# Leaky ReLU of the block MLP: where the bias is added and what the two engines hand each other

### Which function is being tuned?

```python
def _L1_attn_ref(x, ...):
    ...
    m = fwd + bwd                      # two Mamba directions
    mu = jnp.mean(m, axis=-1, keepdims=True)
    var = jnp.mean(jnp.square(m - mu), axis=-1, keepdims=True)
    h = (m - mu) / jnp.sqrt(var + 1e-05) * ln_g + ln_b
    p = jax.nn.leaky_relu(h @ w1.T + b1, negative_slope=0.01) @ w2.T + b2
    return m + p
```

### Which lines change?

ACT now writes 0.01 x (value + bias) to hid, with a scaled copy of the bias, b1s. DVE takes the larger of PSUM value + bias and hid, so DVE reads ps_f and hid where it read hid twice. As DVE now reads ps_f too, PE waits for DVE's use of block f-2 (act_ready) before it writes that PSUM buffer again, not for ACT's (hid_ready). b1s is made once, ahead of the stage's loop.

```diff
+    b1s = sb("b1s", [P, FB])
...
                     for f in range(FB):
-                        pe.wait_ge(hid_ready, ONE + i * FB + f + 1)
+                        pe.wait_ge(act_ready, ONE + i * FB + f + 1)
                         for k in range(2):
                             last = pe.matmul(ps_f[:, f % 2, :], w1[:, k, f * P:(f + 1) * P], ht[:, j, k, :], start=(k == 0), stop=(k == 1))
                         last.then_inc(f_ready, 1)
...
-                def biased(f):
+                def hundredth(f):
                     act.wait_ge(f_ready, ONE + i * FB + f + 1)
                     act.wait_ge(act_ready, ONE + i * FB + f + 1)
-                    act.activation(hid[:, f % 2, :], ps_f[:, f % 2, :], ACT.Identity, bias=b1[:, f:f + 1]).then_inc(hid_ready, 1)
+                    act.activation(hid[:, f % 2, :], ps_f[:, f % 2, :], ACT.Identity, scale=0.01, bias=b1s[:, f:f + 1]).then_inc(hid_ready, 1)
...
+            act.wait_ge(small_bias, ONE + 1)
             run(act, step)
...
-                        dve.scalar_tensor_tensor(pt[:, f, :], hid[:, f % 2, :], 0.01, hid[:, f % 2, :], ALU.mult, ALU.max).then_inc(act_ready, 1)
+                        dve.scalar_tensor_tensor(pt[:, f, :], ps_f[:, f % 2, :], b1[:, f:f + 1], hid[:, f % 2, :], ALU.add, ALU.max).then_inc(act_ready, 1)
...
             for t, v in ((t2_ready, 4), (hid_ready, 2), (act_ready, 2)):
                 dve.sem_inc(t, v)
+            dve.wait_ge(w_loaded, ONE + 16 * N_MLP_W)
+            dve.tensor_scalar(b1s[:, :], b1[:, :], 0.01, None, ALU.mult).then_inc(small_bias, 1)
```

More of the change, by code:

```diff
@@ L1675, in mlp_phase @@
     h_normed, x_normed, turned, turned_copied = (sem(n) for n in ("h_normed", "x_normed", "turned", "turned_copied"))
+    small_bias = sem("small_bias")
     f_ready, hid_ready, act_ready, y_ready, t2_ready = (sem(n) for n in ("f_ready", "hid_ready", "act_ready", "y_ready", "t2_ready"))
@@ L1842, in step @@
                 q = 1 - j
-                def biased(f):
+                def hundredth(f):
                     act.wait_ge(f_ready, ONE + i * FB + f + 1)
                     act.wait_ge(act_ready, ONE + i * FB + f + 1)
-                    act.activation(hid[:, f % 2, :], ps_f[:, f % 2, :], ACT.Identity, bias=b1[:, f:f + 1]).then_inc(hid_ready, 1)
+                    act.activation(hid[:, f % 2, :], ps_f[:, f % 2, :], ACT.Identity, scale=0.01, bias=b1s[:, f:f + 1]).then_inc(hid_ready, 1)
                 if has(i, "b"):
-                    biased(0)
-                    biased(1)
+                    hundredth(0)
+                    hundredth(1)
                 act.wait_ge(var_ready, ONE + i + 2)
@@ L1854, in step @@
                 if has(i, "b"):
-                    biased(2)
-                    biased(3)
+                    hundredth(2)
+                    hundredth(3)
                 if has(i, "a"):
```

### What did one profiled run look like?

How to read it: one execution, slowest core, us unless ns; L and a number is a source line. 1 busy time by engine, 2 the same in 40 slices (tenths; PEclk the granted TensorE clock), 3 DMA queues, 4 the chain that set the end, 5 groups by cost and what they waited for, 6 DMA issues and landing times. The chain is left out here.

```text
span 7396.2 us, 168489 instructions
## 1 busy us (share of the span) xinstructions
PE 6294.4 (85%) x57540; PEld 4374.4 (59%) x57540; DVE 6136.6 (83%) x8266; ACT 4533.7 (61%) x6735; POOL 6095.1 (82%) x4049
## 2 busy tenths in 40 slices
PE   8799999999999848888888888888888887683996
PEld 6667777677777624555555555555555555453885
DVE  5488988898899739999999999999999999572663
ACT  2278888888888626666666666666666665221332
POOL 3489999999999619999999999999999998334665
PEclk9899999999999868989988989989998897896998
DMA  2411011001100241122122122122122211442223
GB/s 82 111 27 26 6 26 26 20 13 26 26 6 13 78 165 64 61 76 73 55 76 72 56 77 77 54 74 78 59 67 77 67 61 44 137 142 96 79 78 108
DMA packets 245185, 473.21 MB, mean 64 GB/s; under 512 B 89052, under 2 KB 150168, under 8 KB 223600
## 3 DMA queue, kind: packets, MB, share of 16 engines
q1 hardware_dynamic: 227696, 426.13, 18.3%
q10 hardware_dynamic: 10880, 25.28, 0.9%
q0 software_dynamic: 6144, 15.93, 0.7%
HBM read 344.15 MB, written 107.23 MB: 61 GB/s over the span
## 5 line engine op out<-in xcount | busy, mean ns | idle before, releaser
L1587 DVE TENSOR_TENSOR_SCAN hh<-mb_ps_da,state,hh 128x512 f32<-128x512 f32 x2016 | 2455.4, 1272 | 81.3 <-POOL hh L1510 58.5
L1510 POOL TENSOR_TENSOR hh<-dtx,bb 128x1024 f32<-128x1024 f32 x1024 | 2402.4, 2371 | 125.6 <-PE mb_ps_y L1214 117.1
L704 POOL TENSOR_TENSOR p_lo<-p_turned 128x512 bf16<-128x512 f32 x2048 | 2055.5, 1039 | 133.7 <-ACT p_turned L681 78.8
L1378 ACT ACTIVATE mb_ps_da<-dt,amat 128x512 f32<-128x512 f32 x2016 | 1374.2, 686 | 1017.2 <-DVE hh L1587 1004.2
L1214 PEld LDWEIGHTS mb_ps_y<-ident,hh 128*128 128x128 f32 x8192 | 1003.7, 149 | 720.4 <-issue 340.3
L1214 PE MATMUL mb_ps_y<-ident,hh 128*128 128x128 f32 x8192 | 1154.1, 288 | 276.9 <-POOL hh L1516 224.4
L718 DVE TENSOR_SCALAR_CACHE_REDUCE prob<-ps_s 128x1024 f32<-128x1024 f32 x1024 | 1246.3, 1217 | 62.5 <-PE ps_s L609 62.5
L675 ACT ACTIVATE prob<-prob,nmx 128x1024 f32<-128x1024 f32 x1024 | 1171.3, 1144 | 19.2 <-DVE nmx L723 19.2
L1594 DVE TENSOR_TENSOR hh<-hh,mb_ps_c 128x1024 f32<-128x1024 f32 x768 | 925.5, 1205 | 120.5 <-PE mb_ps_c L1201 119.9
L681 ACT ACTIVATE p_turned<-ps_t 128x512 f32<-128x512 f32 x1280 | 737.0, 597 | 362.4 <-PE ps_t L622 362.2
L634 PE MATMUL ps_o<-v,p_turned 128*128 128x129 bf16 x8192 | 876.3, 223 | 7.1 <-issue 4.5
(11 more groups left out here) (247 smaller groups left out, 8476.0 us busy)
## 6 DMA issues: line engine op xcount, KB each, us to landing
bb<-mb_bc SPq DMA_DIRECT2D x128, 1024.0 KB, 4.7
cc<-mb_bc SPq DMA_DIRECT2D x256, 256.0 KB, 3.2
mb_u<-u SPq DMA_DIRECT2D x32, 512.0 KB, 4.5
m_dirs<-dtx SPq DMA_DIRECT2D x32, 512.0 KB, 8.3
ex_w<-in_L_ffn_w SPq DMA_DIRECT2D x16, 1024.0 KB, 7.4
xbuf<-ml_zero SPq DMA_DIRECT2D x16, 645.0 KB, 7.5
ex_xr<-xbuf SPq DMA_DIRECT2D x40, 258.0 KB, 2.8
ybuf<-ex_ys SPq DMA_DIRECT2D x40, 256.0 KB, 2.2
```

Of the source, the lines that this page charges most:

```text
L704: pool.tensor_tensor(lo[:, k, ms, :], pt[:, k, ms, :], hi_view[:, k, ms, 1::2], ALU.subtract).then_inc(lo_ready, 1)
L1378: act.activation(decay(s, q, e), dt[:, j, blk, :], ACT.Exp, scale=amat[:, j, blk, r % S:r % S + 1]).then_inc(da_ready, 1)
L1510: pool.tensor_tensor(hh[:, r % RING], dtx[:, j, half(r // S)], bb[:, r % S, :].unsqueeze(1).broadcast_to([P, HK, CH]), ALU.mult).then_inc( ...
L1587: dve.tensor_tensor_scan(h, a, h, state[:, s.j, q % S, blk:blk + 1], ALU.mult, ALU.add).then_inc(scanned, 1)
```

### How long did it take before?

| | |
|---|---|
| time, median of 3 runs | 7408.8 us (7406.42 to 7416.18) |
| the profiled execution, its own time | 7398.29 us |
| its span in the profile | 7396.2 us |
| busy over the span: PE / DVE / POOL / ACT | 85% / 83% / 82% / 61% |
| the MLP stage in the trace, first and last leaky ReLU | 6335.8 to 6673.2 us |

### What happened to the run time?

Change in run time: -0.67%.

The changed kernel takes 7354.2 us (7349.3 to 7356.3) where the kernel before takes 7407.6 us: a ratio of 0.9933, with a 95% interval of 0.9921 to 0.9944, so 53 us faster. On a second chip both were timed again, 7345.3 against 7393.7 us: a ratio of 0.9933 again (0.9916 to 0.9949), 48 us. The profiled execution of the changed kernel took 7349.3 us, with a span of 7347.5 us; between the two profiled spans lie 48.7 us.

A forecast was written before the change was run, and what follows sets the result against it. The prediction took PE's chunk loop to bound the MLP stage, held by DVE at the last leaky ReLU. From 7407.6 us, -33 us of waits and +5 us of hand-over, given as about -27, led to 7382 us, range 7370 to 7398.

The forecast's parts named there:

- Where the loop was held: MLP stage: DVE holds PE's chunk loop only at the last leaky ReLU, where waits for pt sum to 32.8 us.
- The speed of the new operation: Leaky ReLU with one PSUM operand: about 0.7 us each time, where the old one took a median of 1.53 us.
- The sum: MLP stage: -33 us for PE's waits for pt, +5 us for the PSUM buffer held longer, about -27 us.
- The chunk it was read from: One MLP chunk on the timeline before: PE done with logits at 6499.67, then waiting 1.26 us for pt.
- The price of the hand-over: Hidden layer, block 2: PE loses 0.2 to 0.4 us a chunk to the PSUM buffer held longer, 3 to 6 us in all.
- The way to a slower kernel: DVE late to block 0, hidden products of blocks 2 and 3 queue: 56 us less 33, 7432 us; chance of slower 0.04.

### Why the direction was right and the size was not

**The main cause.** Of the gain of 53 us (ratio 0.9933, interval 0.9921 to 0.9944), the 42.7 us in the MLP stage come from VectorE no longer waiting for GpSimd. With both inputs in SBUF, each of the 33 leaky ReLUs that started during one of GpSimd's additions ended 0.55 us after that addition, so it took up to 2.84 us instead of 0.69; with one input in PSUM all 64 take 0.75 us. With GpSimd's two skip additions of each chunk left out (the result then lacks m and the bias b2), and VectorE's operands as they were, the MLP stage takes 286.7 us; with the change it takes 289.8, and before it took 332.5.

**Where the loop was held: right.** The prediction said that VectorE holds TensorE's loop at the last leaky ReLU. TensorE's waits there fell from 32.8 to 3.1 us over the stage, 29.7 us for a forecast of nearly 33.

**The speed of the new operation: right.** The prediction put it at about 0.7 us by the example of a Mamba operation with one PSUM input that kept its speed beside a busy GpSimd. That was argued from one mean, 1205 ns; the trace before bears it out, as all 768 of these operations took 1194 to 1224 ns. The new operation took 749 to 753 ns, also in the middle of a GpSimd addition. The Trainium skill, "SBUF — State Buffer", section "SBUF: two separate sides", says that a GpSimd operation that reads SBUF and a VectorE operation with two SBUF inputs take a shared pair of ports as "an exclusive lock, not a bandwidth split", so that the second to start is blocked until the first is done. The trace agrees: a leaky ReLU that started 0.39 us after a GpSimd addition of 2.67 us took 2.83 us and ended 0.55 us after it.

**The sum: the step that failed.** It took each wait of TensorE at its own length, -33 us in all, added 5 us for the PSUM buffer held longer, and left TensorE's clock at what it was, without a reason. (As written, -33 + 5 is -28, not -27.) But in the kernel before, the long waits brought the granted clock down: in a chunk with a wait of 3.76 us it was 0.87, and the second product behind that wait took 10.14 us instead of 7.17. Over the stage the clock rose from 0.94 to 1.00 with the change, and the second product fell from 129.3 to 114.7 us. Those 14.6 us were missing from the sum. Its two terms alone came to -29.7 + 2.7 = -27.0 us, just the forecast, but by luck: both terms were put too large, by about 3 and 2 us. When the changed kernel was given three needless VectorE operations ahead of the last leaky ReLU of each chunk, with no conflict on GpSimd's side, waits of that size came back (3.35 us in most chunks), the clock fell to 0.90 and the second product rose to 146.0 us; with one such operation and waits of about 1.1 us the clock stayed at 0.99 and the product at 116.1 us. The Trainium skill, "TensorE: Matmul & The Clock Gate", Part 1, says that the engine's clock has two levels, 1.2 and 2.4 GHz, and that the lower is the default, which activity lifts. The trace agrees in that the longest matmul of the second product took 792 ns and the median one 380, near the ratio of 2.4 to 1.2 GHz.

**The chunk it was read from.** The prediction was read from one chunk with a wait of 1.26 us and a clock of 1.00, one of the good ones. The average wait, 32.8 us over 15, was 2.2 us, and the longest 4.0: the numbers themselves said that other chunks were worse. All five chunks with a wait of 3.5 us or more ran at a lower clock, and so did two with waits of 1.97 and 1.43 us that came right behind one of the five; these seven were 22 to 26 us long instead of 20.5.

**The price of the hand-over: right in kind, smaller in size.** It was put at 0.2 to 0.4 us a chunk, 3 to 6 us in all, as VectorE ends block 0 just when TensorE wants its buffer again. The first product grew by 0.12 to 0.21 us a chunk, 2.7 us over the stage with 0.45 of it in the first chunk, which ran at a clock of 0.84 in both kernels. The way to a slower kernel, VectorE coming late to block 0 so that blocks 2 and 3 queue behind it, did not happen. With the new hand-over alone and VectorE's inputs as before, the ratio is 0.9994 (0.9984 to 1.0005): even then no cost shows, as 18.1 us of TensorE's waits ahead of the second product went and 13.1 us ahead of the first one came.

**What stays open.** The stage accounts for 42.7 of the 48.7 us between the two profiled executions; 3.5 of the other 6.0 lie ahead of it and 2.5 behind. The changed kernel's own second trace has the stage begin 3.4 us later than its first, as late as in the kernel before, so the 3.5 us ahead of the stage are likely spread. The measured medians differ by 53.4 us on one chip and 48.4 on another; the profiled execution of the kernel before was 9.3 us under its median, that of the changed kernel 4.9 under its own, and where the other executions lose more was not traced. So of the 53.4 us, 10.7 have no cause that a run shows. Nor does a long wait explain every low clock: with GpSimd's skip additions moved behind the leaky ReLUs, six chunks had a clock of 0.91 or 0.92, though the waits that this added were at most 0.62 us each.

### What carries over to other kernels?

When a VectorE operation with two SBUF inputs has a spread like 0.69 to 2.84 us, look at what GpSimd runs at that moment: give the operation one input from PSUM where it lies there anyway, or take GpSimd's work out of that stretch, and then look where it goes, as it may meet the next operation (moving it gave 0.9964 where the operand gave 0.9933). When a change removes waits of TensorE, don't price them at their length alone: look at the granted clock of the chunks with long waits, and of those right behind them, and at how long the matmuls there take, and add that. And read more than one turn of a loop when the mean wait differs from the one you look at.

### What did the runs show of the hardware that was not expected?

Long waits of TensorE were paid for about one and a half times: in the changed kernel with three needless operations a chunk, 53.6 us more of waits came with 31.3 us more in the second product. Waits of about 1.1 us, with one such operation, were paid for about once, 17.4 us of waits for 18.3 us of the stage.

A VectorE operation with only one tensor input, the normalization of 128x256 values from SBUF to SBUF, is held up by GpSimd as well: 1802 ns in the mean when GpSimd's additions were moved beside it, against 777 before, and 0.41 us undisturbed. In that kernel each of the 31 that started during a GpSimd addition ended 0.15 to 0.16 us after it. The Trainium skill, "GPSIMD Engine Reference", section "1. Specifications", names operations in a mode that uses both ports beside those with two SBUF inputs; which mode the normalization ran in, no trace here shows.
